# Attention: GpSimd adds the exponentials of two key tiles, ScalarE rounds q and k

## The diff under test

GpSimd adds the exponentials of tile 0 into those of tile 1 once the values product has read both, and the product with ones then runs over tiles 1, 2 and 3. These three are issued in steps 0, 2 and 4 of the next group. The rotation on GpSimd is three operations (cosine product, sine product, sum); ScalarE rounds the sum to the high part in step 4, and GpSimd subtracts it for the low part. The order of GpSimd's loop, the places of ScalarE's copies and of VectorE's reciprocals are new as well, and one more swapped load is issued ahead.

```diff
--- before.py
+++ after.py
@@ -621,7 +621,7 @@
     HPF = HEADS // FH
     NG, STEPS, PER_G = C * FH, C * FH * 2 * WT, 2 * WT
     LEAD, RING, KEPT = 11, 3, 4
-    V_AT, M_AT, AV_LAG = 4, 6, 3
+    V_AT, M_AT, AV_LAG, SUM_LAG = 4, 6, 3, 5
     qk = [g_.sb(f"qk_{k}", [P, KEPT, 2, W], F32R) for k in ("high", "low")]
     TERMS = ((0, 0), (1, 0), (0, 1))
     ts = g_.sb("ts", [P, 2, 2, W])
@@ -647,6 +647,7 @@
     o_out = g_.sems("o_out", 2)
     set_up = g_.sem("set_up")
     rot0, roped_first = g_.sem("rot0"), g_.sem("roped_first")
+    cos_made, sin_made, whole_made, high_made, paired = (g_.sem(k) for k in ("cos_made", "sin_made", "whole_made", "high_made", "paired"))
     kept_in = b == B - 1
     planes_in, mix_in = g_.sem("planes_in"), g_.sem("mix_in")
 
@@ -683,11 +684,11 @@
                 sp.wait_ge(divided, g + 1)
                 sp.dma_start(ad[b, g // FH, g % FH * P:(g % FH + 1) * P], osb[:, g % 2]).then_inc(o_out[g % 2], 16)
 
-            for g in range(KEPT):
+            for g in range(KEPT + 1):
                 swap(g)
             for g in range(NG):
-                if g + KEPT < NG:
-                    swap(g + KEPT)
+                if g + KEPT + 1 < NG:
+                    swap(g + KEPT + 1)
                 if not kept_in:
                     store(g)
             if kept_in:
@@ -712,14 +713,29 @@
                 nc.gpsimd.tensor_tensor(tq[:, :], src, cos, ALU.mult).then_inc(rot, 1)
                 pool.wait_ge(swap_in[g % 2], (g // 2 + 1) * 32)
                 nc.gpsimd.tensor_tensor(ts[:, g % 2], ts[:, g % 2], sin, ALU.mult).then_inc(rot, 1)
-                if g >= KEPT:
-                    pool.wait_ge(filled, last_keys(g - KEPT))
                 pool.wait_ge(rot, 4 * g - 2)
                 nc.gpsimd.tensor_tensor(qk[0][:, g % KEPT], tq[:, :], ts[:, g % 2], ALU.add).then_inc(rot, 1)
                 nc.gpsimd.tensor_tensor(tq[:, :], tq[:, :], ts[:, g % 2], ALU.add).then_inc(rot, 1)
                 pool.wait_ge(rot, 4 * g)
                 nc.gpsimd.tensor_tensor(qk[1][:, g % KEPT], tq[:, :], qk[0][:, g % KEPT].bitcast(F32), ALU.subtract).then_inc(roped, 1)
                 pool.wait_ge(roped, g)
+
+            def rotate_rest(g):
+                nc.gpsimd.tensor_tensor(tq[:, :], Q[:, 0:2, g % FH * C + g // FH, 0:W], rope[:, 0:1, :].broadcast_to([P, 2, W]), ALU.mult).then_inc(cos_made, 1)
+                pool.wait_ge(swap_in[g % 2], (g // 2 + 1) * 32)
+                nc.gpsimd.tensor_tensor(ts[:, g % 2], ts[:, g % 2], rope[:, 1:2, :].broadcast_to([P, 2, W]), ALU.mult).then_inc(sin_made, 1)
+                pool.wait_ge(sin_made, g - KEPT + 1)
+                pool.wait_ge(cos_made, g - KEPT + 1)
+                nc.gpsimd.tensor_tensor(tq[:, :], tq[:, :], ts[:, g % 2], ALU.add).then_inc(whole_made, 1)
+
+            def low_of(g):
+                pool.wait_ge(high_made, g - KEPT + 1)
+                nc.gpsimd.tensor_tensor(qk[1][:, g % KEPT], tq[:, :], qk[0][:, g % KEPT].bitcast(F32), ALU.subtract).then_inc(roped, 1)
+                pool.wait_ge(roped, g)
+
+            def pair_tiles(g):
+                pool.wait_ge(valued, g * WT + 2)
+                nc.gpsimd.tensor_tensor(pt[:, 1], pt[:, 1], pt[:, 0], ALU.add).then_inc(paired, 1)
 
             def divide(g):
                 pool.wait_ge(inverted, 2 * g + 2)
@@ -734,9 +750,14 @@
             for g in range(1, KEPT):
                 rotate(g)
             for g in range(NG):
-                divide(g)
-                if g + KEPT < NG:
-                    rotate(g + KEPT)
+                if KEPT <= g + KEPT - 1 < NG:
+                    rotate_rest(g + KEPT - 1)
+                pair_tiles(g)
+                if KEPT <= g + KEPT - 1 < NG:
+                    low_of(g + KEPT - 1)
+                if g:
+                    divide(g - 1)
+            divide(NG - 1)
 
         @block.tensor
         def _(pe):
@@ -790,15 +811,17 @@
                 ins.then_inc(valued, 1)
 
             def sums(g, t):
-                if t == 0 and g:
-                    pe.wait_ge(r_copied, g)
+                if t == 1:
+                    pe.wait_ge(paired, g + 1)
+                    if g:
+                        pe.wait_ge(r_copied, g)
                 for h in range(HPF):
                     ins = nc.tensor.matmul(ps_r[h * DH:(h + 1) * DH, :], ones[:, :], pt[:, t, h],
-                                           start=(t == 0), stop=(t == WT - 1))
+                                           start=(t == 1), stop=(t == WT - 1))
                 ins.then_inc(summed, 1)
 
             pe.wait_ge(set_up, 3)
-            for n in range(-LEAD, STEPS + AV_LAG):
+            for n in range(-LEAD, STEPS + SUM_LAG):
                 ahead = n + LEAD < STEPS
                 if ahead:
                     if (n + LEAD) % PER_G == 0:
@@ -818,8 +841,10 @@
                     for j in range(2):
                         below_maximum(n, j)
                 m = n - AV_LAG
-                if m >= 0:
-                    (sums if m % 2 else values)(m // PER_G, m // 2 % WT)
+                if 0 <= m < STEPS and m % 2 == 0:
+                    values(m // PER_G, m // 2 % WT)
+                if n >= PER_G and n % PER_G in (0, 2, 4):
+                    sums(n // PER_G - 1, 1 + n % PER_G // 2)
                 if n % PER_G == V_AT and 0 <= n // PER_G + 1 < NG:
                     turn_values(n // PER_G + 1)
                 if n % PER_G == M_AT and 0 <= n // PER_G + 1 < NG:
@@ -829,9 +854,8 @@
         def _(act):
             def exponentials(n):
                 g, t = n // PER_G, n // 2 % WT
-                k = g * WT + t
-                if k >= WT:
-                    act.wait_ge(summed, k - WT + 1)
+                if g:
+                    act.wait_ge(summed, 3 * (g - 1) + t) if t else act.wait_ge(paired, g)
                 for j in range(2):
                     e, h = turn["keys", n, j], n % 2 * 2 + j
                     act.wait_ge(filled, e + 1)
@@ -858,17 +882,23 @@
                 nc.scalar.copy(osb[:, g % 2], ps_o[:, :]).then_inc(o_copied, 1)
 
             def copy_sums(g):
-                act.wait_ge(summed, (g + 1) * WT)
+                act.wait_ge(summed, (g + 1) * 3)
                 if g >= 2:
                     act.wait_ge(divided, g - 1)
                 nc.scalar.copy(rsb[:, g % 2], ps_r[:, :]).then_inc(r_copied, 1)
 
-            for n in range(-LEAD, STEPS + AV_LAG + 1):
-                m = n - AV_LAG - 1
-                if m >= 0 and m % PER_G == PER_G - 2:
-                    copy_products(m // PER_G)
-                if m >= 0 and m % PER_G == PER_G - 1:
-                    copy_sums(m // PER_G)
+            def high_of(g):
+                act.wait_ge(whole_made, g - KEPT + 1)
+                act.wait_ge(filled, last_keys(g - KEPT))
+                nc.scalar.copy(qk[0][:, g % KEPT], tq[:, :]).then_inc(high_made, 1)
+
+            for n in range(-LEAD, STEPS + SUM_LAG + 1):
+                if n >= PER_G and n % PER_G == 2:
+                    copy_products(n // PER_G - 1)
+                if n >= PER_G and n % PER_G == 5:
+                    copy_sums(n // PER_G - 1)
+                if n % PER_G == 4 and KEPT <= n // PER_G + KEPT - 1 < NG:
+                    high_of(n // PER_G + KEPT - 1)
                 if 0 <= n < STEPS:
                     exponentials(n)
                 if n % PER_G == V_AT and 0 <= n // PER_G + 1 < NG:
@@ -911,15 +941,14 @@
 
             rotate_first()
             dve.wait_ge(set_up, 3)
-            for n in range(-LEAD, STEPS + AV_LAG + 3):
+            for n in range(-LEAD, STEPS + PER_G):
                 if n + LEAD < STEPS:
                     for j in range(2):
                         maximum(n, j)
                     if (n + LEAD) % PER_G == PER_G - 1:
                         split_maxima((n + LEAD) // PER_G)
-                m = n - AV_LAG - 2
-                if m >= PER_G - 1 and m % PER_G in (PER_G - 1, 0):
-                    invert((m - PER_G + 1) // PER_G, (m + 1) % PER_G)
+                if n >= PER_G and n % PER_G >= 6:
+                    invert(n // PER_G - 1, n % PER_G - 6)
 
 
 RQ = P // WT
```

## The computation

```python
q = _rope(split_heads(_conv(_mcl(x, Wq, bq), q_conv_w, q_conv_b, 3)))
k = _rope(split_heads(_conv(_mcl(x, Wk, bk), k_conv_w, k_conv_b, 3)))
v = split_heads(_conv(_mcl(x, Wv, bv), v_conv_w, v_conv_b, 3))
qk = jnp.einsum('bceqd,bcekd->bceqk', q, k) / math.sqrt(h)
a = jax.nn.softmax(qk, axis=-1)
o = jnp.einsum('bceqk,bcekd->bceqd', a, v)
# _rope(t): t * cos + rot * sin, rot = neighbouring features swapped, one negated
```

## Where the time went without the edit

| | before |
|---|---|
| median of the runs | 2405.63 us |
| profiled execution: its time / its span | 2402.03 / 2400.3 us |
| TensorE busy | 2137.0 us (89%) |
| VectorE busy | 1398.5 us (58%) |
| ScalarE busy | 984.8 us (41%) |
| GpSimd busy | 1032.7 us (43%) |
| exponential, ScalarE L838, 512 of them | 278.0 us, mean 595 ns |
| product with values, L788, 1024 instructions | 138.1 us |
| product with ones, L796, 1024 instructions | 136.3 us |

### Profiler output for the unedited kernel

The page is one execution under the profiler, slowest core; times in us unless marked ns, Lnnn a source line. Parts: engine busy times, 40 slices in busy tenths (PEclk is TensorE's granted clock), DMA queues, the critical chain, the costliest instruction groups (busy, mean ns, idle before and its releaser), DMA issues. The chain is left out here.

```text
span 2400.3 us, 36071 instructions
## 1 busy us (share of the span) xinstructions
PE 2137.0 (89%) x13392; PEld 1456.7 (61%) x13392; DVE 1398.5 (58%) x2090; ACT 984.8 (41%) x1813; POOL 1032.7 (43%) x692
## 2 busy tenths in 40 slices
PE   4898799999778999989599999999999958994998
PEld 3788644444664444434487777877877835663676
DVE  5344567776355777634344444445445459986995
ACT  2320045556003555533353444535545434523551
POOL 3430346673024776423132232323323338854893
PEclk9999789999887999999799999999999978997999
DMA  8647401110650001314524424234243147726782
GB/s 313 201 190 261 155 23 41 41 54 15 201 176 27 28 28 37 128 54 163 193 88 145 146 88 145 95 138 145 94 157 127 53 145 220 212 92 164 209 228 65
DMA packets 132357, 305.01 MB, mean 127 GB/s; under 512 B 16131, under 2 KB 27267, under 8 KB 123875
## 3 DMA queue, kind: packets, MB, share of 16 engines
q1 hardware_dynamic: 114018, 269.26, 34.5%
q10 hardware_dynamic: 18176, 33.56, 4.0%
HBM read 222.38 MB, written 67.80 MB: 121 GB/s over the span
## 5 line engine op out<-in xcount | busy, mean ns | idle before, releaser
L896 DVE TENSOR_REDUCE at_nm<-at_ps_a 128x1 f32<-128x512 f32 x512 | 326.2, 679 | 178.1 <-PE at_ps_a L748 178.1
L1272 DVE TENSOR_TENSOR ml_f_low<-ml_f,ml_f_high 128x512 fp32r<-128x512 f32 x128 | 177.1, 1383 | 389.9 <-ACT ml_f_high L1247 389.9
L1321 POOL TENSOR_TENSOR ml_ht_low<-ml_hf,ml_ht_high 128x512 fp32r<-128x512 f32 x128 | 166.1, 1298 | 544.2 <-ACT ml_hf L1244 544.2
L838 ACT ACTIVATE at_pt<-at_ps_c 128x512 f32<-128x512 f32 x512 | 278.0, 595 | 231.2 <-PE at_ps_c L765 231.2
L1243 ACT ACTIVATE ml_ht_high<-ml_ps_h,ml_b1t 128x512 fp32r<-128x512 f32 x128 | 88.2, 689 | 377.6 <-PE ml_ps_h L1182 316.6
L1193 PE MATMUL ml_ps_o<-ml_f_high,ml_ht_high 128*128 128x512 f32 x512 | 201.4, 393 | 21.1 <-DVE ml_f_low L1272 11.9
L1182 PE MATMUL ml_ps_h<-ml_xt_high,ml_f_high 128*128 128x512 f32 x512 | 205.0, 400 | 10.5 <-issue 7.0
L1182 PE MATMUL ml_ps_h<-ml_xt_low,ml_f_high 128*128 128x512 f32 x512 | 201.9, 394 | 0.0
L1182 PE MATMUL ml_ps_h<-ml_xt_high,ml_f_low 128*128 128x512 f32 x512 | 201.9, 394 | 0.0
L1193 PE MATMUL ml_ps_o<-ml_f_high,ml_ht_low 128*128 128x512 f32 x512 | 199.9, 390 | 0.0
L1193 PE MATMUL ml_ps_o<-ml_f_low,ml_ht_high 128*128 128x512 f32 x512 | 199.7, 390 | 0.0
(11 more groups left out here) (225 smaller groups left out, 5172.7 us busy)
## 6 DMA issues: line engine op xcount, KB each, us to landing
ml_f<-in_L_conv_fc_weight SPq DMA_DIRECT2D x64, 1024.0 KB, 4.9
cv_z<-z_scratch SPq DMA_DIRECT2D x104, 384.0 KB, 3.8
z_scratch<-pj_z SPq DMA_DIRECT2D x64, 384.0 KB, 2.6
at_ts<-at_q SPq DMA_DIRECT2D x64, 256.0 KB, 2.4
sa_xw<-x SPq DMA_DIRECT2D x36, 256.0 KB, 4.7
sb_xw<-x SPq DMA_DIRECT2D x36, 256.0 KB, 4.8
pj_x<-in_x SPq DMA_DIRECT2D x8, 1024.0 KB, 13.4
at_q<-in_x SPq DMA_DIRECT2D x32, 256.0 KB, 3.1
```

The costliest lines, as they stand in the source:

```text
L838: nc.scalar.activation(pt[:, t, h], ps_c[:, e % RING], ACT.Exp).then_inc(emptied, 1)
L896: nc.vector.tensor_reduce(nm[:, g % 2, t, h:h + 1], ps_a[:, e % RING], AX_X, ALU.max, negate=True).then_inc(maxed, 1)
L1272: nc.vector.tensor_tensor(f2p[1][:, s % 2], f2[:, s // CH % 2, s % CH], f2p[0][:, s % 2].bitcast(F32), ALU.subtract).then_inc(f2_low, 1)
L1321: nc.gpsimd.tensor_tensor(hT[1][:, s % 2], hf[:, s % 2], hT[0][:, s % 2].bitcast(F32), ALU.subtract).then_inc(h_low, 1)
```

## Timing with the edit

Change in run time: +1.2%.

The changed kernel takes 2430.6 us in the median (2427.92 to 2433.85, 4 runs) against 2404.22 us for the kernel before in the same comparison: 26 us more, a ratio of 1.0118 with a 95% interval of [1.0096, 1.0139] (the ratio is formed from the fast runs of both kernels, here all of them, and isn't the quotient of the two medians, 1.0110).

The account below looks back on a forecast made before the run. The prediction took a closed loop through GpSimd, ScalarE and TensorE as the bound: 2.0 us over eleven periods, plus start and end terms, made about 23 us per batch, 46 us in two, so 2450 us, range 2418 to 2475 us.

Parts of the forecast that it names:

- the loop through GpSimd: GpSimd's operations, ScalarE's rounding and exponentials, and TensorE's step 5 wait in a circle: 22 us over eleven periods per batch.
- The length of the loop: One pass from a pair sum to the next in groups with rotation: about 20.5 us, 2.0 us more than before.
- the half microsecond for handovers: Waits between engines, counted within the forecast 20.5 us of one pass.
- The pair sum: GpSimd's addition over 128x2048: about 4.6 us, by the slope from smaller GpSimd operations.
- The worth of the dropped product: TensorE, never pausing, loses one of four products with ones, 0.99 us, leaving about 17.5 us per group.
- strongest way to the other side: TensorE keeps 17.5 us per group, saving 1.0 us in 32 groups: 2374 us; faster by over 0.2% had chance 0.12.
- The reciprocals: VectorE, steps 6 and 7: about 0.9 us of stall each, 19.3 us per group where GpSimd isn't in the way.
- a late first pair sum: At each batch's start, GpSimd's addition comes late behind the first three rotations: some 3 us.
- the end of a batch: Two sums at the end of each batch add 1 to 2 us.
- the last groups were to give back: The last groups of each batch return 1 to 3 us.

## Review

### Why the prediction was right in direction and too high in size

The prediction was 2450 us in a range of 2418 to 2475 us, with a chance of 0.85 for slower. The time was 2430.6 us: slower, 26 us over the kernel before where 46 us was forecast. A group is four heads, and TensorE takes it in eight steps, numbered 0 to 7; the pair sum is GpSimd's addition of tile 0's exponentials to tile 1's.

**The main cause is the loop through GpSimd, and it was named.** The prediction said that the pair sum, the low part, the division and the three rotation operations, then ScalarE's rounding, the exponentials of step 4 and TensorE's step 5 form a closed loop longer than a group: each waits for the one ahead of it, and step 5 ends with the values product that the next pair sum waits for. It is: 19.92 us against 18.52 us, 22 times, 31 us. With ScalarE's rounding moved from step 4 to step 6, and nothing else changed, a group took 18.60 us and the kernel 2400.6 us, level with the 2403.9 us of the kernel before in that comparison.

**The length of the loop was put too high.** The prediction had 20.5 us. GpSimd's part was forecast at 15.5 us and took 15.4 us. What was over lay in the rest, 5.0 us forecast and 4.5 us measured: the rounding took 1.05 us and not 1.1 us, the pair of exponentials 1.07 us and not 1.2 us, and the first exponential began 0.09 us before the rounding's recorded end, so that the half microsecond for handovers was too much: 0.2 us was left of it. A loop is compared with the period it replaces, so an error of 0.6 us in 20.5 us made 2.0 us per period out of 1.4 us: 44 us in place of 31 us. This is the term that missed most.

**The pair sum was sized well.** Extrapolating from 128x512 and 128x1024 gave 4.6 us; it took 4.56 us. The Trainium skill's page "GPSIMD Engine Reference", section 3.1, gives 4497 ns for an addition of two operands of 2048 fp32 elements; this trace agrees within 2%.

**The worth of the dropped product was misread.** The prediction held that TensorE never pauses, took 0.99 us off its group for the product with ones that falls away, and called 17.5 us the rest. Apart from the last group of a batch, which has no scores left to make ahead, no group came below 17.9 us in any kernel, also with the reciprocals cut to 16 columns and the rounding moved to step 6. Leaving the same product out of the kernel before, and changing nothing else, saved nothing: 18.53 us per group, 2402.7 us against 2403.9 us. The distance from the start of a product to the next step is how long TensorE is occupied, and TensorE looked busy nearly all the time (it paused for 0.17 us per group), but behind it ScalarE's exponentials had to empty the PSUM banks: the step with transposes lasted 2.53 us without its product, where 2.72 us less 0.99 us would be 1.73 us. That left a gain of 0.19 us, and the next step took it back, waiting 0.36 us instead of 0.17 us for a maximum behind the first reciprocal. So the change had hardly anything to win, and its strongest way to the other side, 2374 us by 17.5 us per group, was not open.

**The reciprocals were a smaller limit than forecast, and also a second way around.** The prediction had 0.9 us of stall for each of the two and 19.3 us for a group without rotation; such a group took 18.57 us, with a wait of 0.47 us for a maximum behind the second of them. Step 6 lasted longer than the prediction thought, for the exponentials' sake, and the first reciprocal ran in its shadow. With both reciprocals cut to 16 columns and the rounding in step 6, a group took 18.07 us. The prediction missed that the reciprocals also lead into the division, and so into the loop: with the pair sum halved, which shortens the named loop by 2.2 us, the time per group fell by 0.28 us only, to 19.64 us, because the division then waited 2.0 us for the second reciprocal. With the reciprocals short alone it stayed at 19.92 us; with both short it fell to 18.07 us.

**The start cost nothing.** The 3 us for a late first pair sum behind the three first rotations did not come: GpSimd had been idle for 9.4 us when that pair sum could start at 329.47 in the first batch. The 1 to 2 us for the end of a batch did come, 1.5 us for each; the 1 to 3 us that the last groups were to give back did not: the last three of the first batch took 54.5 us together and 54.6 us in the kernel before.

**The sum itself.** By the prediction's own terms a batch is 22 + 3 + 1 to 2 us less 1 to 3 us, which is 23 to 26 us; its 23 us per batch is the low end of that, without a reason given. The attention took 32.2 us more in two batches by the profiled executions, and the 6.2 us that the stages behind it took less were in no term.

**Why the rounding stalled step 5.** ScalarE works through its list in order: the exponentials of step 4 start at 483.33 us of the span, behind the rounding that had waited for GpSimd until 482.37, and TensorE idled 1.29 us for them. The Trainium skill says so on the page "PSUM — Partial Sum Buffer", section "Engine vs sequencer instructions" ("ScalarE/VectorE/GpSimdE queues are strict FIFO"), and these rows agree. That the rounding's own 1.05 us was not the cost is shown twice. Moved to step 6 it added nothing to TensorE's waits; left in step 4, with the pair sum halved and the reciprocals cut to 16 columns, it ran in a gap and the group took 18.07 us.

Not settled: the stages behind the attention, whose code is unchanged, took 6.2 us less in the profiled execution after the change than in the one before it. It doesn't look like chance, on one execution of each kernel: with the changed kernel and its five variants they took 1349.1 to 1355.1 us, with the kernel before and its one variant 1358.3 and 1358.9 us. No run was aimed at the reason, which stays open.

### What to carry to other kernels

When work moves to an engine that is half idle, add up not its load but every closed path that the new waits make, through the engines' fixed order; a path 1.4 us longer than the period cost 31 us here, and moving one short operation behind the work that it held up gave 29 us of it back. Halving one link told that a second path was only 0.28 us shorter, so look for the next longest path before pricing a cure. And before taking work off the engine that looks fully busy, leave that work out alone: here the dropped product was worth nothing, since the emptying of the PSUM banks took most of what it left free and a wait for VectorE the rest.

### What the runs showed of the hardware

With the reciprocals cut to 16 columns, in the kernel otherwise as changed, the end of the first batch ran at a mean granted clock of 0.56 (603 to 632 us of the span), nearly all of it at the lower level, 1.2 GHz of 2.4; eight instructions of a product with ones then took 1.94 us instead of 1.07 us. In the same stretch of the changed kernel the clock was 1.00. In the 18 us ahead of it TensorE was busy for 17.26 us in the one and 16.79 us in the other, at a clock of 1.00 in both. A total of a single run can thus hide a period that is unchanged, which the timeline still shows.
